# Background scatters of edge records: groups of four columns instead of seven, and another split over the six stages

**Profiler page.** The page is one execution under the profiler, slowest core; times in us unless marked ns, Lnnn a source line. Parts: engine busy times, 40 slices in busy tenths (PEclk is TensorE's granted clock), DMA queues, the critical chain, the costliest instruction groups (busy, mean ns, idle before and its releaser), DMA issues. The chain is left out here.

```text
span 4136.8 us, 61917 instructions
## 1 busy us (share of the span) xinstructions
PE 3187.9 (77%) x11552; PEld 1463.3 (35%) x11552; DVE 2815.9 (68%) x6786; ACT 849.4 (21%) x2383; POOL 2924.1 (71%) x3047
## 2 busy tenths in 40 slices
PE   7688810799997669898488897948888791888878
PEld 6455500455553433333233333422222240222224
DVE  9889913898997745555555555848777762777765
ACT  1122200677776600000000000310000050000004
POOL 8777777677775667777677776767777675777750
PEclk8899955899999865555565555979999995999999
DMA  4222101677772533333533333327777612777763
GB/s 138 85 91 94 56 9 35 226 209 210 209 209 60 162 92 105 104 105 105 131 105 104 105 105 84 88 61 209 210 210 209 179 65 73 209 209 209 210 176 115
DMA packets 219870, 555.52 MB, mean 134 GB/s; under 512 B 65386, under 2 KB 73202, under 8 KB 219440
## 3 DMA queue, kind: packets, MB, share of 16 engines
q0 software_dynamic: 165664, 438.90, 37.8%
q1 hardware_dynamic: 54112, 115.44, 8.3%
HBM read 507.95 MB, written 46.19 MB: 134 GB/s over the span
## 5 line engine op out<-in xcount | busy, mean ns | idle before, releaser
L1341 PE MATMUL g_part<-g_rows,g_hot 128*128 128x256 f32 (+1 forms) x3328 | 1815.0, 645 | 476.9 <-DVE g_hot L1305 244.0
L1326 DVE TENSOR_TENSOR k_acc<-k_acc,g_part 128x256 f32 (+1 forms) x1664 | 922.3, 554 | 589.7 <-PE g_part L1341 571.5
L1341 PEld LDWEIGHTS g_part<-g_rows,g_hot 128*128 128x128 f32 x3328 | 646.8, 241 | 1644.7 <-DVE g_hot L1305 999.2
L1298 POOL DMA_INDIRECT g_rows<-x,g_index x832 | 787.5, 946 | 289.8 <-PE g_part L1341 223.3
L1305 DVE TENSOR_SCALAR g_hot<-k_columns,k_rec 128x128 f32<-128x128 f32 x1254 | 453.3, 362 | 129.2 <-PE g_part L1341 63.5
L1096 PE MATMUL at_part<-at_rows,at_hot 128*128 128x512 f32 x832 | 457.6, 634 | 48.4 <-DVE at_hot L1108 20.8
L1061 POOL DMA_INDIRECT at_rows<-h_table,at_index x416 | 395.0, 949 | 137.1 <-issue 62.5
L1298 POOL DMA_INDIRECT g_rows<-x_scaled_w,g_index x416 | 393.4, 946 | 135.7 <-issue 108.4
L1298 POOL DMA_INDIRECT g_rows<-hidden_scaled,g_index x416 | 393.7, 946 | 131.2 <-issue 103.5
L633 POOL DMA_INDIRECT edges_by_dst<-fr_records,f_dst_slots x392 | 377.0, 962 | 119.5 <-issue 118.6
L1078 ACT ACTIVATE at_rows<-at_rows,gat_att 128x128 f32<-128x128 f32 x1248 | 408.1, 391 | 122.1 <-DMA at_rows<-h_table,at_index 114.9
(11 more groups left out here) (336 smaller groups left out, 3329.2 us busy)
## 6 DMA issues: line engine op xcount, KB each, us to landing
f_rows<-low_rows SPq DMA_DIRECT2D x28, 896.0 KB
x<-n_out SPq DMA_DIRECT2D x75, 256.0 KB, 2.1
g_rows<-x,g_index POOLq DMA_INDIRECT x832, 3.6
n_x<-x SPq DMA_DIRECT2D x50, 256.0 KB, 2.8
at_rows<-h_table,at_index POOLq DMA_INDIRECT x416, 3.7
g_rows<-x_scaled_w,g_index POOLq DMA_INDIRECT x416, 2.7
g_rows<-hidden_scaled,g_index POOLq DMA_INDIRECT x416, 2.7
f_x_in<-in_x SPq DMA_DIRECT2D x25, 256.0 KB, 2.7
```

Of the source, the lines that this page charges most:

```text
L1298: pool.indirect_dma_start(rows[:, n, :], None, table, bass.IndirectOffsetOnAxis(index[:, h, n:n + 1], 0)).then_inc(gathered[n], 16)
L1326: dve.tensor_tensor(here, here, part[n % RING][:, 0:width].unsqueeze(1), ALU.add).then_inc(added, 1)
L1341: pe.matmul(part[u % RING][:, 0:width], hot[:, u % RING, :], rows[:, u % BT, :], start=True, stop=True).then_inc(summed, 1)
```

**Timings so far.**

- profiled execution: 4138.63 us, span 4136.8 us
- busy: TensorE, VectorE, GpSimd: 3187.9, 2815.9, 2924.1 us
- scatters in mx: 28, starts from 674.3 to 732.8 us
- scatters in bn: 28, starts from 1281.3 to 1319.7 us
- scatters in n1 to n4: 336, starts from 1355.5 to 3463.8 us
- one scatter in n1 to n4, in bn, in mx (median): 958, 972, 1434 ns
- landing of a scatter after its issue: 2.1 / 2.2 / 8.1 us (least, median, most)
- k_acc adds (128x256 and 128x512): 554 ns mean, 1664 of them; one 128x512 tensor op 0.69 us

**Task.**

```python
x = _layernorm(x + gat(x, src, dst, edge_attr_4))        # 4 heads, softmax over edges by dst, batch norm
x = _layernorm(x + gcn(x, src, dst, edge_weight))        # 512 -> 256 -> 512, unit rows
x = _layernorm(x + sage(x, src, dst, edge_weight))       # x @ W_self.T + mean of neighbours @ W_neigh.T
# the fourth: dst, src = (edge_index[0], edge_index[1])
support = jnp.matmul(input, weight)
messages = support[src] * edge_vals[:, None]
output = jax.ops.segment_sum(messages, dst, num_segments=input.shape[0]) + bias
```

**Patch.** A group holds four columns where it held seven. The shares in groups become columns as follows: mx 28 to 40, bn 28 to 48, n1 70 to 80, n2 14 to 8, n3 140 to 128, n4 112 to 88. The sum stays 392.

```diff
-SC_EACH = 7
+SC_EACH = 4
...
-        shares = (4, 4, 10, 2, 20, 16)
+        shares = (10, 12, 20, 2, 32, 22)
         assert sum(shares) * SC_EACH == EC
```

**Effect.** The kernel needs nearly the same time, 0.46% more.

The changed kernel takes 4157.78 us (median of 8 runs, 4156.58 to 4159.48), the kernel before 4138.78 us in the same runs: ratio 1.0046, 95% interval 1.0035 to 1.0057, so 19 us or 0.5% slower. The spans of the two profiles differ by the same 19.0 us.

A forecast was written before the change was run, and what follows sets the result against it. Each short stage was taken to end with its own work or GpSimd's last scatter and landing, whichever is later; 19 + 3 + 21 - 1 - 5 - 25 = +12 us gave 4152 us, range 4142 to 4160.

The forecast's parts named there:

- Each short stage ends with its own work or with GpSimd's scatters, so sum over the stages: Six short stages: each ends with its own work or GpSimd's last scatter landing, whichever is later; sum +12 us.
- A group of four takes 5.9 us: GpSimd's scatter groups: 9.68 us for seven less 3 x 1.26 gives 5.9 us, 1.47 us per column against 1.38.
- sage_output (n4) gives 25 us, gcn_output (n3) 5 us: n4 and n3: GpSimd ends both; n4 130 us against 155, 25 less; n3 189 against 194, 5 less.
- The maxima cost 19 us: Stage mx: slack under 5 us; three more group heads, then three groups, end near 759, 19 us more.
- Batch norm costs 3 us, the rest fits in its slack: Stage bn: TensorE works until about 1350 us; 12 groups, 71 us from 1281, land near 1353, 3 us more.
- gat_output (n1) costs 21 us: Stage n1: GpSimd, busy until about 1457 us, ends last; 118 us against 97, 21 us more.
- gcn_hidden (n2) is VectorE's, so fewer columns bring 1 us at most: Stage n2: 50 VectorE operations, about 0.4 us each, last as long as 14 columns; 8 columns bring at most 1 us.
- Strongest way to the other side: 7 us faster, if n2 was GpSimd's, and much slips in beside VectorE: n2 ended by GpSimd (8 us less), mx adds 10, bn within slack: 4133 us; faster by over 0.2% had chance 0.05.

**Why the prediction was right, and 7 us short.**

The forecast was 12 us more, about 4152 us in a range of 4142 to 4160, most likely slower by over 0.2%. It came out 0.5% slower, at 4157.78 us, near the upper end of the range.

The main cause of the 19 us is the smaller group. Each group pays a head of 0.84 us of GpSimd time (two copies and the wait for them: four columns take 5.89 us, and four scatter steps alone 4 x 1.263), and the change made 98 groups out of 56. With the same number of columns under every stage and 48 groups the kernel took 4115.3 us instead of 4157.78, 0.85 us for each head taken away. The new split alone is no loss: with groups of four and nearly the old split the kernel took 4169.4 us, 28.9 us more than the kernel before in the same runs, against 19 us with the new split. So the finer groups cost some 29 us and the split gives back about ten of them.

- **"Each short stage ends with its own work or with GpSimd's scatters, so sum over the stages".** Right. After the change GpSimd ends all of them, with the pass of gcn_hidden (n2) in doubt: there the last scatter ends 0.8 us behind VectorE's last operation. The sum by stage was +20.2, +13.0, +24.4, -4.1, -6.9 and -26.6 us where +19, +3, +21, -1, -5 and -25 had been forecast. The 7 us by which the sum fell short are a net figure: batch norm took 10 us more than forecast and n1 3, while n2, n3 and n4 together gave nearly 7 us more than forecast. That these made up for half of the miss is luck.

- **"A group of four takes 5.9 us".** Right: in the changed kernel a group's first scatter starts at 1485.35 us and the next one's at 1491.24, 5.89 us later. It could be worked out from groups of seven because the copy's price hardly depends on the columns: 0.20 us for four, 0.20 for seven, and 0.21 in the kernel with groups of eleven.

- **"sage_output (n4) gives 25 us, gcn_output (n3) 5 us".** Right: 26.6 and 6.9. In both, the scatters outlasted every other engine before the change (in n4 by 55 us) and still do after it (by 29 us).

- **"The maxima cost 19 us".** Right, 20.2. VectorE ended at 739.5 us and GpSimd at 734.7, which looked like a slack of 5 us, but the step from the last scatter to the next stage takes 5.5 us (734.7 to 740.3 before, 755.1 to 760.6 after), and the one from VectorE's end 0.8. Both were on the edge before, so nearly everything added counted: with 32 columns in place of 28, and 8 groups in place of 4, the scatters ended 7.7 us later and the stage took 6.9 us more.

- **"Batch norm costs 3 us, the rest fits in its slack".** This is the step that failed: it took 13.0 us. The term priced all twelve groups at the quiet 5.9 us, 71 us in all, though the scatters now run on into the 13.8 us in which VectorE subtracts the mean. There a scatter takes 2.4 to 2.7 us, not 0.96, and a copy 1.9 to 2.8, not 0.2. The 48 scatters spanned 79.1 us from first to last start; with the subtraction cut to one value per tile they spanned 70.4 us and batch norm took 8.7 us less. The trace before had a hint of it: the one scatter of that stage that lay under the subtraction took 3.48 us. The Trainium skill, in the page "SBUF — State Buffer", section "SBUF: two separate sides", says that VectorE and GpSimd share a pair of ports as an exclusive lock, and that a VectorE operation with two SBUF inputs holds it against a GpSimd operation that reads SBUF; the trace agrees for the copies, which read SBUF, as they end about one per VectorE operation. The scatters are held in the same way, but no row shows what in a scatter waits. The other two errors of the term nearly cancel: from the last scatter's end to the next stage 6.0 us went by, where the prediction had counted a landing of 2; and the stage had ended before the change with VectorE at 1353.7 us, not with TensorE at 1350.

- **"gat_output (n1) costs 21 us".** Nearly right, 24.4. The scatters alone took 124.0 us from first to last start against 100.4, 23.6 more, where the quiet price gives 21.0. Their median was 976 ns, not 958: here too they run beside VectorE for most of the stage. The step to the next stage grew by another 0.8 us (8.7 against 7.9).

- **"gcn_hidden (n2) is VectorE's, so fewer columns bring 1 us at most".** Wrong by 3 us, on the good side: it gave 4.1. VectorE's 50 operations were priced at 0.4 us each, which is not the k_acc mean that the prediction names for it (0.554 us), and with nothing overlapped, while a pair starts every 0.66 us. VectorE was done at 2015.3 us before the change, and the last scatter ended at 2019.9: GpSimd ended the stage.

- **"Strongest way to the other side: 7 us faster, if n2 was GpSimd's, and much slips in beside VectorE".** Half of the first came: n2 was GpSimd's, but gave 4.1 us and not 8: its last scatter took 5.89 us, and VectorE's own work had ended only 4.6 us before the last scatter to begin with. The second did not: the maxima cost 20.2 us and not 10, and beside VectorE a scatter becomes dearer (median 1434 ns there before the change, against 958 in the node passes).

What stays open: larger groups under the same split gave n1 11.4 us and n3 9.8 us where 0.84 us a head makes 8 and 13. Which head falls beside which VectorE operation shifts with the group size, and that was not taken apart.

**What to carry to other kernels.**

Work put in the background of a stage is free up to the stage's own end, less the time from the last background operation to the next stage, 3 to 11 us here where GpSimd's scatters came last; beyond it, it costs in full, per item and per group. So find the fixed price of a group (here 0.84 us per head, against 1.26 per item) and take larger groups (up to eleven columns were tried here) before moving shares about. And price background work beside a busy engine from rows that lie beside that engine, not from quiet ones.

**What the runs showed of the hardware that was not expected.**

- A GpSimd scatter beside back-to-back VectorE operations can wait very long. In n2 of the changed kernel the eighth scatter took 5.89 us, from 2067.76 to 2073.65 us, and it ended 0.8 us after VectorE's stream of 50 operations, most of them 0.34 and 0.47 us long and without gaps, which ended at 2072.8 us:

```profile
2067.76 5.89 POOL L194 DMA_INDIRECT edges_by_src<-n_sc_rec,n_sc_row  x1 [0.30 <-issue]
...
2071.82 0.47 DVE L1717 SCALAR_TENSOR_TENSOR n_hid<-k_acc,k_dinv,wb_b 128x256 f32<-128x256 f32 x1
2072.21 0.60 DVE L1723 TENSOR_SCALAR k_acc<-n_hid,k_dinv 128x256 f32 x2
```

- Three scatters just ahead of it in the same stream took 0.96 to 0.99 us, so the same neighbour costs next to nothing or 5 us. It is no accident of one run: in the kernels with nearly the old split, with larger groups and without the subtraction, all with groups of four in n2, the eighth scatter took 5.88 to 5.89 us too, while with groups of seven the longest took 1.94. The traces do not say what decides it.
- From the end of the last scatter to the first instruction of the next stage it took 5.5 us behind mx, 6.0 behind bn, 8.7 behind n1, 3.1 behind n2, 3.8 behind n3 and 9.4 behind n4 (11.3 before the change), while behind VectorE's last operation in bn, before the change, it took 0.7 us. What sets these steps was not taken apart.
